# Two layers of group norm, channel mixing and an 8x8 Fourier filter: another tile turned ahead, stores ahead of loads, and the last half mix split by columns

### What is the reference?

```python
def _L0_conv_ref(x, w_proj, fft_filter):          # P = 8; _L1_conv_ref is the same
    y = jnp.einsum('oc,bchw->bohw', w_proj, x)
    yp = y.reshape(b, c, H // P, P, W // P, P).transpose(0, 1, 2, 4, 3, 5)
    f = jnp.fft.rfft2(yp.astype(jnp.float32))
    f = f * fft_filter                            # one factor for each channel and frequency
    yp = jnp.fft.irfft2(f, s=(P, P))
    return yp.transpose(0, 1, 2, 4, 3, 5).reshape(b, c, H, W)
# _gn: group norm with 32 groups and no affine part
x = x + _L0_conv_ref(_gn(x), w0, filter0)         # x: (4, 192, 256, 256) f32
x = x + _L1_conv_ref(_gn(x), w1, filter1)
return x
```

### Which lines change?

Three things. The tile turned ahead (`PRE_TURNED`) is the third and no more the second, so the second tile now comes by transposing loads and the third by plain ones. In SyncE's queue, from the second tile's stores on, the six pairs of stores of a tile go ahead of all four quarters of the loads two tiles on; before, the first of the quarters went ahead of them (it still does for the first tile's stores). The second half of the last tile's mix is split into two parts by output columns: each part takes all its 32 slots with 96 of the 192 columns (8 units of 4 slots, each of 20 matmuls of 96 columns), the first three of the inverse's six steps need only the first part, and the first two of them run inside the second part, behind its units 3 and 5. The diff:

```diff
--- before.py
+++ after.py
@@ -66,6 +66,7 @@
 LOAD = SLOTS // LOADS
 GROUP = 2 * CH // P
 HALVES = 3
+PRE_TURNED = 2
 WTILES = 5
 GRAM_END = GROUPS_K * 3 * CH
 
@@ -309,7 +310,7 @@
 
         def load(sp, t, c):
 
-            if t == 1:
+            if t == PRE_TURNED:
                 sp.dma_start(quarter(c).rearrange("p x n -> p (x n)"), pre_turned.ap()[c]).then_inc(hl_in[c], 16)
             else:
                 sp.dma_start_transpose(quarter(c), kept_quarter(t, c)).then_inc(hl_in[c], 16)
@@ -722,11 +723,25 @@
             return ps[:, 4 * (1 - inverted % 2) + n % 4, 0:UNIT * CH]
 
         def inverse_set(t, u):
+
+            if t == OWN - 1 and u < len(INVERT_BEHIND):
+                return (t + len(INVERT_BEHIND) - 2) % 2
             return (t + u) % 2
+
+        def same_banks(t, u):
+
+            m = t * WIDES + u
+            return m - 1 if u == 0 or t == OWN - 1 and u < len(INVERT_BEHIND) else m - 2
+
+        def part_unit(part, i):
+            return MIXES - HALF_UNITS + PART_UNITS * part + i
         HALF_UNITS = UNITS // 2
         TURN_AFTER = [3, 7, 11, 14, GROUPS_K - 1]
         TURN_FROM = {g: last + 1 for g, last in zip(TURN_AFTER, [-1, *TURN_AFTER])}
         MIXES = OWN * UNITS
+        PART_UNITS, PART_COLS = HALF_UNITS // 2, CH // 2
+        PART_SLOTS, PART_WIDES = 2 * UNIT, WIDES // 2
+        INVERT_BEHIND = [3, 5]
 
         def layer_operands(g):
 
@@ -740,9 +755,19 @@
             for t in range(OWN):
                 if t + 1 < OWN:
                     yield "mix", t + 1, 0
-                yield "invert", t, 0
                 if t + 1 < OWN:
-                    yield "mix", t + 1, 1
+                    yield "invert", t, 0
+                    if t + 2 < OWN:
+                        yield "mix", t + 1, 1
+
+
+            for part in range(2):
+                for i in range(PART_UNITS):
+                    yield "part", part, i
+                    if part and i in INVERT_BEHIND:
+                        yield "unit", OWN - 1, INVERT_BEHIND.index(i)
+            for u in range(len(INVERT_BEHIND), WIDES):
+                yield "unit", OWN - 1, u
 
         def half_of(t, c):
             return mixed[:, (2 * t + c) % HALVES]
@@ -780,7 +805,7 @@
                 sp.wait_ge(low_stored, 16 * OWN)
                 sp.wait_ge(high_stored, 16 * OWN)
                 for c in range(LOADS):
-                    sp.dma_start_transpose(quarter(c), kept_quarter(1, c)).then_inc(pre_in[c], 16)
+                    sp.dma_start_transpose(quarter(c), kept_quarter(PRE_TURNED, c)).then_inc(pre_in[c], 16)
                 for c in range(LOADS):
                     sp.wait_ge(pre_in[c], 16)
                     sp.dma_start(pre_turned.ap()[c], quarter(c).rearrange("p x n -> p (x n)")).then_inc(pre_out[c], 16)
@@ -797,14 +822,15 @@
                             load(sp, t, c)
                 next_loads(1, range(LOADS))
                 for t in range(OWN):
-                    next_loads(t + 2, [0])
+                    if t == 0:
+                        next_loads(2, [0])
                     for u in range(WIDES):
                         m = t * WIDES + u
                         sp.wait_ge(o_done, 2 * m + 2)
                         for j in range(2):
                             sp.dma_start(out[t, 2 * u + j],
                                          out_home(t, u)[:, CPAIRS * j:CPAIRS * (j + 1), :]).then_inc(o_out[O_HOME[u]], 16)
-                    next_loads(t + 2, range(1, LOADS))
+                    next_loads(t + 2, range(1 if t == 0 else 0, LOADS))
                 for home in O_HOMES:
                     sp.wait_ge(o_out[home], 32 * O_HOME.count(home) * OWN)
 
@@ -867,9 +893,20 @@
                         dst = out_home(t, u)[:, :, HALF * h:HALF * h + HALF].rearrange("p q (r n) -> p q r n", r=2)
                         act.activation(dst, src, ACT.Copy, scale=FIN[:, t:t + 1]).then_inc(o_done, 1)
 
+                def leave_part(part, i):
+
+                    n = part_unit(part, i)
+                    act.wait_ge(mix_ready, n + 1)
+                    act.copy(half_of(OWN - 1, 1)[:, PART_WIDES * part:PART_WIDES * (part + 1), PART_SLOTS * i:PART_SLOTS * (i + 1), :],
+                             mix_bank(OWN - 1, 1, n).rearrange("p (s u c) -> p u s c", s=PART_SLOTS, u=PART_WIDES)).then_inc(mix_left, 1)
+
                 for kind, t, h in phases():
                     if kind == "mix":
                         leave(t, h)
+                    elif kind == "part":
+                        leave_part(t, h)
+                    elif kind == "unit":
+                        finish(t, h)
                     else:
                         for u in range(WIDES):
                             finish(t, u)
@@ -983,19 +1020,39 @@
                                 mm = pe.matmul(dst, hl[:, s, x, :], W[:, k, w, :], start=(w == 0 and s > 0), stop=(w == WTILES - 1))
                         mm.then_inc(mix_ready, 1)
 
-                def invert(t):
+                def mix_part(part, i):
+
+                    n = part_unit(part, i)
+                    if part == 0 and i % (PART_UNITS // 2) == 0:
+                        pe.wait_ge(hl_in[2 + i // (PART_UNITS // 2)], 16 * OWN)
+                    if part == 0 and i == 0:
+
+                        pe.wait_ge(o_done, 2 * (WIDES * (OWN - 1) - 1))
+                    pe.wait_ge(mix_left, n - 3)
+                    for j in range(PART_SLOTS):
+                        s = SLOTS // 2 + PART_SLOTS * i + j
+                        dst = mix_bank(OWN - 1, 1, n)[:, PART_COLS * j:PART_COLS * (j + 1)]
+                        for w, x in enumerate((0, 0, 1, 1, 2)):
+                            mm = pe.matmul(dst, hl[:, s, x, :], W[:, FREQ_OF[s], w, PART_COLS * part:PART_COLS * (part + 1)],
+                                           start=(w == 0), stop=(w == WTILES - 1))
+                    mm.then_inc(mix_ready, 1)
+
+                def invert(t, units):
                     two = [half_of(t, c) for c in range(2)]
-                    for u in range(WIDES):
+                    for u in units:
                         m = t * WIDES + u
                         pe.wait_ge(turned, WIDES * (2 * t + 1) + u + 1)
-                        if u == 1:
-
-                            pe.wait_ge(mix_left, min(UNITS * (t + 1) + HALF_UNITS, MIXES))
+                        if t + 1 < OWN and u == 1:
+
+                            pe.wait_ge(mix_left, UNITS * (t + 1) + HALF_UNITS)
+                        if t + 1 == OWN and u == len(INVERT_BEHIND):
+
+                            pe.wait_ge(mix_left, MIXES)
                         for c in range(2):
                             for a in range(2):
                                 for r in range(ROWS):
                                     if m >= 2 and c == 0 and a == 0:
-                                        pe.wait_ge(o_done, 2 * (m - (1 if u == 0 else 2)) + r // 2 + 1)
+                                        pe.wait_ge(o_done, 2 * same_banks(t, u) + r // 2 + 1)
                                     rows = slice(BLOCK * r, BLOCK * r + BLOCK)
                                     mm = pe.matmul(psO[inverse_set(t, u)][r][HALF * a:HALF * a + HALF, :], inv_sb[rows, c, :],
                                                    two[c][rows, u, :, WIDE * a:WIDE * a + WIDE], start=(c == 0), stop=(c == 1),
@@ -1009,8 +1066,12 @@
                 for kind, t, h in phases():
                     if kind == "mix":
                         mix(t, h)
+                    elif kind == "part":
+                        mix_part(t, h)
+                    elif kind == "unit":
+                        invert(t, [h])
                     else:
-                        invert(t)
+                        invert(t, range(WIDES))
 
             @block.vector
             def _(dve):
@@ -1184,15 +1245,19 @@
 
                 def turn(t, c):
 
-                    dve.wait_ge(mix_left, UNITS * t + HALF_UNITS * (c + 1))
                     half = half_of(t, c)
                     for u in range(WIDES):
+                        if (t, c) == (OWN - 1, 1):
+                            if u % PART_WIDES == 0:
+                                dve.wait_ge(mix_left, part_unit(u // PART_WIDES, PART_UNITS))
+                        elif u == 0:
+                            dve.wait_ge(mix_left, UNITS * t + HALF_UNITS * (c + 1))
                         v = half[:, u].rearrange("p s c -> p c s")
                         dve.transpose(v, v).then_inc(turned, 1)
 
-                for kind, t, h in phases():
-                    if kind == "mix":
-                        turn(t, h)
+                for t in range(OWN):
+                    for c in range(2):
+                        turn(t, c)
 
 
 # ---- launch ----
```

### Where does the old version spend its time?

The page is one execution under the profiler, slowest core; times in us unless marked ns, Lnnn a source line. Parts: engine busy times, 40 slices in busy tenths (PEclk is TensorE's granted clock), DMA queues, the critical chain, the costliest instruction groups (busy, mean ns, idle before and its releaser), DMA issues. The chain is left out here.

```text
span 648.4 us, 15486 instructions; the slowest of 8 cores (639.7 to 648.4 us)
## 1 busy us (share of the span) xinstructions
PE 577.2 (89%) x6385; PEld 518.1 (80%) x6385; DVE 443.9 (68%) x980; ACT 375.5 (58%) x685; POOL 114.2 (18%) x100
## 2 busy tenths in 40 slices
PE   3198999999999999999996999889899999399982
PEld 3198999999999999999985877668799585198651
DVE  0276778988887888878887895997178647218461
ACT  4786393875939478493610930267555956266854
POOL 0150420705115070430655000000000000000000
PEclk9589999999999999999997899889899999799997
DMA  8779999698998979869784999999667899999928
GB/s 234 258 223 298 226 265 256 208 277 206 291 198 278 259 213 287 196 232 264 179 223 72 183 262 204 283 224 203 120 261 196 283 213 191 307 266 193 369 105 318
DMA packets 192877, 151.17 MB, mean 233 GB/s; under 512 B 167572, under 2 KB 172456, under 8 KB 191528
## 3 DMA queue, kind: packets, MB, share of 16 engines
q1 hardware_dynamic: 191672, 148.50, 88.6%
q10 hardware_dynamic: 1136, 1.68, 0.9%
HBM read 68.33 MB, written 56.68 MB: 193 GB/s over the span
## 5 line engine op out<-in xcount | busy, mean ns | idle before, releaser
L470 PE MATMUL ps<-region,big 128*128 128x128 f32 x1392 | 161.3, 278 | 6.0 <-DVE high_low L608 5.6
L470 PEld LDWEIGHTS ps<-region,big 128*128 128x128 f32 x1392 | 159.1, 194 | 7.1 <-issue 6.9
L1191 DVE STREAM_TRANSPOSE big<-big 128x1024 f32<-128x1024 f32 x48 | 94.8, 2082 | 81.8 <-ACT big L856 81.8
L983 PEld LDWEIGHTS ps<-region,high_low 128*128 128x128 f16 x1280 | 107.1, 99 | 7.1 <-issue 4.6
L983 PE MATMUL ps<-region,high_low 128*128 128x192 f16 x1280 | 109.1, 249 | 2.4 <-DMA high_low<-kept 2.0
L372 ACT ACTIVATE region<-big 128x1024 f16<-128x1024 f32 x96 | 100.4, 1047 | 10.2 <-DMA big<-x_gram 10.0
L523 PE MATMUL ps<-region,high_low 128*128 128x64 f16 x512 | 98.6, 193 | 0.0
L659 DVE SCALAR_TENSOR_TENSOR region<-ps,tscale,region 128x512 f32<-128x512 f32 x119 | 86.9, 747 | 16.7 <-PE ps L530 16.0
L856 ACT COPY big<-ps 128x384 f32<-128x384 f32 x128 | 60.8, 481 | 47.5 <-PE ps L983 47.4
L1000 PE MATMUL ps<-big,inv_sb 32*64 32x512 f32 x768 | 53.3, 618 | 12.3 <-ACT big L868 9.7
L395 ACT ACTIVATE big<-ps 128x504 f16<-128x504 f32 x88 | 49.9, 589 | 21.6 <-PE ps L470 19.9
(11 more groups left out here) (204 smaller groups left out, 858.7 us busy)
## 6 DMA issues: line engine op xcount, KB each, us to landing
big<-x_gram SPq DMA_DIRECT2D x96, 512.0 KB, 5.5
kept<-high_low SPq DMA_DIRECT2D x8, 3072.0 KB, 17.2
out<-big SPq DMA_DIRECT2D x32, 512.0 KB, 6.7
out<-wts SPq DMA_DIRECT2D x16, 512.0 KB, 6.4
pre_turned<-high_low SPq DMA_DIRECT2D x4, 1536.0 KB, 22.2
high_low<-pre_turned SPq DMA_DIRECT2D x4, 1536.0 KB, 6.6
big<-by_frequency SPq DMA_DIRECT2D x1, 3264.0 KB, 17.1
big<-by_frequency SPq DMA_DIRECT2D x3, 768.0 KB, 20.9
```

The source lines that it names most:

```text
L470: mm = pe.matmul(psD[b % 4][:, P * q:P * (q + 1)], xring[:, i % XRING, 4 * (b % 2) + q, :], fwd_sb[:] if b < unscaled(t) else fwd_scale[:, ...
L983: mm = pe.matmul(dst, hl[:, s, x, :], W[:, k, w, :], start=(w == 0 and s > 0), stop=(w == WTILES - 1))
L1191: dve.transpose(v, v).then_inc(turned, 1)
```

### What were the times without the change?

| what | us |
|---|---|
| time, median of 3 runs | 658.2 (651.82 to 676.79) |
| profiled execution, time | 650.2 |
| profiled execution, span of the slowest core (core 6) | 648.4 |
| spans of the eight cores | 639.7 to 648.4 |
| TensorE busy (matmuls) | 577.2 (89%) |
| VectorE busy | 443.9 (68%) |
| ScalarE busy | 375.5 (58%) |
| granted TensorE clock, mean of core 6 | 0.954 of full speed |

### Did it help?

New time over old: 0.9943, so faster.

The kernel after the change took 649.75 us (median of 20 runs), the one before 653.48 us beside it: a ratio of 0.9943, 95% interval 0.9916 to 0.997. The profiled execution took 644.29 us, with a span of 642.5 us on core 2; the eight spans are 635.7 to 642.5 us (before: 639.7 to 648.4). In some executions the cores of one or both dies were granted a lower clock and took some per cent longer; the medians here are over all executions, but the ratios compare only those without it.

The account below looks back on a forecast made before the run. TensorE sets the pace in the last 190 us except where SyncE's queue is late; 4 us gained in the middle plus 2 at the end make 6 us less, about 651 on the measured median; predicted 650 us, range 641 to 660.

Parts of the forecast that it names:

- the middle: Last 190 us, ahead of the end: waits removed less waits given back, net 4 us gained, likely between 0 and 8.
- The stall in the second tile's inverse: Second tile's part: with plain loads for the third tile, 2.0 + 9.7 + 2.5 = 14.2 us go.
- The price of the order: Fourth tile's transposing loads behind the stores: about 8 us waiting ahead of its mix, another 2 us at third tile's stores.
- The end: Last half mix, inverse and stores: 320 matmuls at 42 to 56 ns, stores start earlier; 0 to 4.6 us gained, say 2.
- The rival that would have made it slower: At the end, weight loads hold narrow matmuls at 99 ns each: adds 18 us, about 664; slower by over 2%: 0.06.
- Transposing loads: Fourth tile's four in SyncE's queue: start near 557.5, first lands 16 to 18 us later, fourth leaves near 592.

Follow-up runs that it names:

- the repetition: The kernel after the change, unaltered, run again beside the kernel before: 646.11 us, ratio 0.9921 (0.9888 to 0.9954).

### Why the prediction came out right, and where its steps missed

**The main cause.** Three things were changed: the third tile and no more the second is turned ahead of time, so that its loads are plain ones; all four transposing loads of a tile stand behind the stores in SyncE's queue; and the last half mix (the second half of the last tile's channel mix) is split by columns. Averaged over the cores, the kernel became 4.4 us shorter (4.9 in the repetition), and 3.2 us (3.0) of it came at the end, from the split. The other two parts together gave 0.7 us (1.0), and what is left stands ahead of the changed part: they removed 13.7 us around the stall in the second tile's inverse, and 11.7 us came back around the last tile's late loads and 1.4 us in the first tile's inverse. With the new order alone the kernel took the time it took before (1.0006) at the same clock, and on a second chip, which granted a clock of about 0.91 and not 0.95, two kernels with the split took 3.3 us less than one without, from the start of the last half mix to the end.

The new order is what keeps the gain small. On the second chip, turning the third tile ahead alone, on the kernel before, gave 0.9885 (7.7 us); adding the new order to it gave 0.9949, so there the order costs 4.3 us; adding the split to it, in the old order, gave 0.9835, 3.4 us less again, though the intervals of 0.9885 and 0.9835 overlap. The fastest kernel relative to the one before was the change without its new order. At the higher clock the whole change gave 0.9943, and 0.9921 in the repetition.

**The number: partly luck.** I forecast 650 us and 6 us less than before. It came out at 649.75 us, but the kernel before took 653.48 us beside it and not the 658.2 that I started from, so the measured gain is 3.7 us (5.2 in the repetition, 0.9921). 658.2 less 6 is also 652 and not the 651 that I wrote. Of the forecast gain 4 us were in the middle and 2 at the end; it was 0.7 and 3.2. The term that was mis-sized is the middle, and the end made up for a part of it.

**The stall in the second tile's inverse: right.** I forecast that 14.2 us of waiting and slow matmuls go, since four transposing loads had held SyncE's queue ahead of that tile's stores and plain loads hardly hold it. The mean over the cores is 12.3 us in the inverse and 1.4 in the mix before it. What I did not see is that two parts of the change each remove most of it: with the order alone the inverse fell from 24.9 to 15.5 us, and with the tile alone, at the lower clock, it took 13.7, and there the order added nothing (13.6). (No trace shows the stall of the kernel before at that clock.) Once the loads are plain, the order has no stall left to remove, and only its price is left.

**The price of the order: right in kind, too small by about 2 us.** I forecast 8 us of waiting ahead of the last tile's mix and 2 us in the third tile's inverse; it was 6.3 us ahead of the mix, 2.7 in it and 2.7 in the inverse. The wait was 6.4 us on the mean of the cores (5.7 to 7.5), since the first quarter landed 14.9 us after its issue at 555.2 and not 16 to 18. What the sum lacked is the half mix behind it, 16.5 us for 13.8. I had let the slow matmuls after the wait hide partly behind the second quarter. On three of the cores they do hide behind it, and the quarter itself is what is late: its matmuls wait another 0.7 to 0.9 us and start, on core 2, 24.9 us after the first quarter's issue. On the other five no such wait is seen, and the slow matmuls cost 1.8 to 2.7 us. The windows of the kernel after, core 2, show the clock (columns: window, length, then busy us and count of PE, PEld, DVE, ACT and POOL, the granted clock, DMA share, GB/s):

```profile
560.00:570.00 10.00, 4.04 (x49) 3.81 (x47) 5.42 (x3) 2.82 (x6) 0.00 (x0) 0.87 1.13 248
570.00:580.00 10.00, 9.23 (x82) 8.31 (x82) 5.91 (x4) 3.82 (x8) 0.00 (x0) 0.79 0.91 173
580.00:590.00 10.00, 9.90 (x144) 7.85 (x144) 2.58 (x2) 4.89 (x10) 0.00 (x0) 1.00 1.06 178
```

The granted clock of 0.79 in 570 to 580 is a mean: a part of the stretch at the lower of its two levels (1.2 GHz), the rest at 2.4. TensorE had stood still for 6.1 us before. The third tile's inverse took 2.7 us more than before, for 2 forecast. On core 2 ScalarE stood 4.7 us there for a store that had been issued only when the fourth transposing load had left the queue. In the chain of waits of the kernel after, it reads:

```profile
586.89 6.55 SPq L316
...
593.48 0.58 SPq L831
...
594.10 5.84 DMA out<-big
```

**One loss was not in the sum: 1.4 us in the first tile's inverse** (12.5 to 13.9). It comes with the tile turned ahead, as the order alone left it at 12.5. At the lower clock it was 13.6 to 13.7 whether the second or the third tile was turned ahead, so the loss does not show there. The first store of that tile is issued at 500.3, while a plain load of 1,536 KB issued at 494.9 is in flight until 503.4; in the kernel before, the last load had landed when the store was issued at 504.8. The store's landing in the chain of before and in that of after:

```profile
505.18 3.78 DMA out<-big
```

```profile
500.64 5.72 DMA out<-big
```

The windows of the 13 us up to the inverse, before and after, show the DMA share of 0.72 and of 1.04:

```profile
487.00:500.00 13.00, 13.00 (x157) 12.78 (x157) 11.79 (x6) 7.20 (x16) 0.00 (x0) 1.00 0.72 205
```

```profile
483.00:496.00 13.00, 13.00 (x159) 12.88 (x157) 11.61 (x6) 7.18 (x15) 0.00 (x0) 1.00 1.04 225
```

That the fuller DMA engines delay the store is read from these numbers and was not tried by itself.

**The end: right in kind, and more than forecast.** I had 2 us, from narrow matmuls of 42 to 56 ns each and from stores that start earlier. The row of 240 matmuls of 96 columns in 10.37 us is 43.2 ns for each; the 320 take 14.1 us where the 160 wide ones took 13.4. So the split costs 0.7 us of TensorE's time, and of the 2.6 us wait for VectorE's turn half is left (1.3 us). TensorE ends 0.9 us sooner, measured from the start of the half mix, and the span ends 2.3 us sooner after that: 3.2 us. By then a third of the tile's stores are out of the way, and the last three stores land 5.1 to 5.8 us after their issue, for 6.6 to 7.5 before; that the first causes the second is argued and was not tried by itself. The change without its split took 41.7 us from the start of the last half mix to the end of the span; two kernels with the split, on the same chip, took 38.4.

**The rival that would have made it slower fell.** It was that narrow matmuls are held by the 99 ns that a weight load is busy, which would have cost 18 us. A weight load's busy time overlaps its neighbours (98 ns for each of the 320, in the kernel after); what counts is the distance between starts, and that was 43.2 ns. In the stage of the Gram matrices, matmuls of 128 columns, each with its own weight load, start 50 to 60 ns apart:

```profile
150.06 0.22 PE L529 MATMUL ps<-region 128*128 128x128 f16 x1
150.11 0.22 PE L530 MATMUL ps<-high_low,region 128*128 128x128 f16 x1
150.17 0.22 PE L529 MATMUL ps<-region 128*128 128x128 f16 x1
```

The Trainium skill, "TensorE: Matmul & The Clock Gate", section "Back-to-back issue gap", states about 81 ns between matmuls of 128 columns in a sustained stream of weight load and matmul pairs. The trace differs: 43.2 ns at 96 columns, 50 to 60 ns at 128 and 83 ns at 192, each with its own load of 128x128 weights, and the measurement decides. From the Trainium skill's figure on the same page for an isolated gap, N / 2.4 + 2.5 ns, an estimate is 42.5 ns at 96 columns, and the trace's stream comes that close with 43.2 ns.

**Transposing loads.** The prediction let the last tile's four hold the queue for 34.5 us, from 557.5 to 592; they held it for 38.25 us on core 2 and 35.8 to 38.5 us over the cores. The Trainium skill, "DMA: Bandwidth & Descriptors", section "Latency and other measured facts", gives 261 GB/s for a transposing DMA whose middle dimension is not contiguous. Four quarters of 1,536 KB in 38.25 us of the queue make 164 GB/s, and one at the median hold of 7.6 us in the kernel before makes 207 GB/s. Both are below that figure; but they go by the hold of the queue, which need not be the time of the transfer.

**What stays open.** What the old order would give at the higher clock with the rest of the change was not run there. On the second chip the wait that the order causes was 3.9 us on the mean (2.5 to 4.7) and 6.4 us at the higher clock, so the loss is probably larger there. In the run with one quarter put back ahead of the stores, two cores were granted 0.95 and 0.97 of the full clock in this stretch (core 2 of the kernel after: 0.92): from the start of the second tile's inverse to the last half mix they took 61.3 and 56.5 us, for 63.4 to 67.6 us on the cores of the kernel after. That points the same way, but it is two cores.

### What carries over to other kernels?

A fix in the data (loads that hold the queue only briefly) and a fix in the order (stores ahead of loads) for the same stall do not add up (here each took most of the same stall, and the order then cost 4.3 us): measure each alone, and take back the one that is left with only its price. In a queue that works in program order, look for its idle stretches first, and put a long transfer there if its buffer is free. Splitting the last stage by output columns pays when the narrow pieces cost little more (here 5 per cent of the matmul time) and let both the next engine and the final stores start earlier.

### What did the runs show of the hardware that I had not expected?

The two chips granted different clocks to the same kernel before, 0.95 and 0.90 on the mean, with medians of 653 to 655 and of 671 us. Ratios of single parts need not carry over: at the lower clock TensorE's phases are longer and it comes later to a late load, and the wait ahead of the last tile's mix was 3.9 us there for 6.4. Plain loads of 1,536 KB, with a median landing of 6.6 us in the kernel before, landed after 15.3 us in the kernel after, where three of the four were issued within 10 us right behind the stores of a tile (514.2 to 524.4); TensorE waited for none of them, as each was issued 17 us or more before its use.
